# Attention groups written out instead of looped, with the first two heads' probabilities turned wholly on TensorE

**Profile.** The page is one execution under the profiler, slowest core; times in us unless marked ns, Lnnn a source line. Parts: engine busy times, 40 slices in busy tenths (PEclk is TensorE's granted clock), DMA queues, the critical chain, the costliest instruction groups (busy, mean ns, idle before and its releaser), DMA issues.

```text
span 1582.2 us, 22807 instructions
## 1 busy us (share of the span) xinstructions
PE 1539.9 (97%) x7260; PEld 1257.2 (79%) x7260; DVE 1025.0 (65%) x2071; ACT 769.4 (49%) x1480; POOL 696.1 (44%) x624
## 2 busy tenths in 40 slices
PE   9989999999999999999999899999999999999998
PEld 7767887787878788888877678877878778888886
DVE  7867777777776463445567777776777675535534
ACT  6565565555555442232446655554555554332321
POOL 4534544444443263453444544443552451742632
PEclk9999999999999999999999999999999999999999
DMA  5013322332221120220230233322332210210201
GB/s 199 32 59 126 103 90 100 111 103 84 96 90 41 54 81 14 67 66 14 86 135 17 94 104 111 117 81 84 116 109 81 67 67 27 80 54 27 66 0 53
DMA packets 95343, 122.81 MB, mean 78 GB/s; under 512 B 5648, under 2 KB 63504, under 8 KB 95120
## 3 DMA queue, kind: packets, MB, share of 16 engines
q1 hardware_dynamic: 94960, 120.35, 23.1%
q10 hardware_dynamic: 288, 1.31, 0.2%
HBM read 88.08 MB, written 33.55 MB: 77 GB/s over the span
## 4 chain that ended last, share of the span: by engine, by line
PE 66%; POOL 12%; issue 8%; ACT 6%; DVE 6%; DMA 1%; POOLq 0%; DVEq 0%; ACTq 0%; SPq 0%
PE bank L719 44%; PE bank L905 10%; PE bank L868 7%; POOL area L672 4%; POOL prob L661 3%; POOL area L679 3%; PE bank L744 3%; ACT prob L949 2%; DVE prob L1157 1%; PE bank L738 1%; PE bank L827 1%; ACT xn L992 1%; ACT area L972 1%; DVE area L1064 1%; ACT area L967 1%
## 5 line engine op out<-in xcount | busy, mean ns | idle before, releaser
L719 PE MATMUL bank<-xt,area 128*128 128x512 f32 x2304 | 538.2, 390 | 1.8 <-DVE prob L1209 1.4
L719 PE MATMUL bank<-area 128*128 128x512 f32 (+1 forms) x2160 | 523.9, 380 | 3.7 <-DVE area L1064 1.4
L719 PEld LDWEIGHTS bank<-xt,area 128*128 128x128 f32 x2304 | 431.1, 188 | 92.3 <-DVE prob L1209 2.2
L719 PEld LDWEIGHTS bank<-area 128*128 128x128 f32 x2160 | 374.5, 190 | 71.8 <-DVE area L1064 2.3
L661 POOL TENSOR_SCALAR prob<-prob,srec,any_valid 128x512 f32<-128x512 f32 x256 | 213.2, 835 | 398.6 <-DVE srec L1167 395.5
L672 POOL TENSOR_TENSOR area<-raw,area 128x512 fp32r<-128x512 f32 (+2 forms) x136 | 222.3, 1643 | 155.7 <-ACT area L1030 155.2
L868 PE MATMUL bank<-area,v_all 128*128 128x512 f32 x768 | 224.5, 402 | 21.2 <-DVE area L1064 7.8
L1064 DVE TENSOR_TENSOR area<-bank,area 128x512 fp32r<-128x512 f32 x256 | 174.8, 689 | 95.9 <-ACT area L1003 42.9
L949 ACT ACTIVATE prob<-prob,smin 128x512 f32<-128x512 f32 x256 | 184.4, 720 | 75.7 <-DVE smin L1157 74.2
L683 POOL TENSOR_TENSOR area<-prob,area 128x512 fp32r<-128x512 f32 x64 | 110.8, 1763 | 237.6 <-ACT area L1045 237.6
L1209 DVE TENSOR_TENSOR prob<-bank,xn 128x512 f32<-128x512 f32 x64 | 44.3, 691 | 255.3 <-ACT xn L1034 252.8
(11 more groups left out here) (86 smaller groups left out, 1350.1 us busy)
## 6 DMA issues: line engine op xcount, KB each, us to landing
blocks<-turned SPq DMA_DIRECT2D x112, 256.0 KB, 2.0
area<-blocks SPq DMA_DIRECT2D x112, 256.0 KB, 2.9
raw<-in_L_ffn_w_gate_up SPq DMA_DIRECT2D x32, 512.0 KB, 3.5
raw<-in_L_xattn_Wqk SPq DMA_DIRECT2D x16, 640.0 KB, 4.6
raw<-in_L_xattn_Wo SPq DMA_DIRECT2D x16, 512.0 KB, 3.6
raw<-in_L_ffn_w_down SPq DMA_DIRECT2D x16, 512.0 KB, 3.6
raw<-in_x_cols SPq DMA_DIRECT2D x8, 512.0 KB, 6.6
x<-in_x SPq DMA_DIRECT2D x4, 1024.0 KB, 8.1
```

Of the source, the lines that this page charges most:

```text
L719: last = nc.tensor.matmul(dst, w, m, start=(k, i) == (0, 0), stop=(k, i) == (len(pairs) - 1, 2))
```

**Timings so far.**

- time, median of 3 runs: 1582.4 us (1581.63 to 1583.71)
- the profiled execution: its own time, its span: 1584.03 us, 1582.2 us
- TensorE (PE) busy: 1539.9 us, 97%
- VectorE (DVE) busy: 1025.0 us, 65%
- ScalarE (ACT) busy: 769.4 us, 49%
- GpSimd (POOL) busy: 696.1 us, 44%
- chain that ended last, shares: PE 66%, POOL 12%, issue 8%, ACT 6%, DVE 6%
- VectorE's block turning, L1182: 112 times, mean 1085 ns
- TensorE's waits at PV, L868: for L1064 (VectorE) 7.8 us, L679 (GpSimd) 7.6 us, L1174 (VectorE) 3.2 us

**Task.**

```python
q = (text_hidden @ Wq).reshape(B, T_text, N_HEADS, HEAD_DIM).transpose(0, 2, 1, 3)
k = (vision_tokens @ Wk).reshape(B, T_vis, N_KV_HEADS, HEAD_DIM).transpose(0, 2, 1, 3)
v = (vision_tokens @ Wv).reshape(B, T_vis, N_KV_HEADS, HEAD_DIM).transpose(0, 2, 1, 3)
...
scores = jnp.einsum('bhtd,bhsd->bhts', q, k) / scale
scores = jnp.where(mask, scores, -jnp.inf)
attn = jax.nn.softmax(scores, axis=-1)
...
out = jnp.einsum('bhts,bhsd->bhtd', attn, v)
out = out.transpose(0, 2, 1, 3).reshape(B, T_text, N_HEADS * HEAD_DIM)
return out @ Wo
```

**Patch.** Groups 2 to 5 are written out by a Python loop on all engines, and on SyncE's queue the groups 0 to 5. In the first two heads of each pair all four blocks of probabilities are turned on TensorE, and the order of steps in these heads is another one; the steps TZ for the first head, at the end of the layers before, are gone. SyncE waits for the fourth head's blocks (k = 3) before it loads the next weights, and for the eighth's before the other two loads. In the odd group the first output product of the group before (Y) stands ahead of the last two products with V, and the splits of WK and WV stand in the second head, behind its first scores.

```diff
--- before.py
+++ after.py
@@ -108,17 +108,21 @@
         xt[1][0], xt[1][1], fc[0][3], st[0][3], xt[1][2], xt[1][3], ("K", 1), fc[1][0], st[1][0], ("LN", 0), ("WQ", 0),
         ("WQ", 1), fc[1][1], st[1][1], fc[1][2], st[1][2], xt[0][0], xt[0][1], fc[1][3], st[1][3], xt[0][2], xt[0][3],
         ("Q", 0, 0), ("LN", 1), ("V", 0, 0), s[0][0][0], s[0][0][1], ("Q", 0, 1), ("V", 0, 1), xt[1][0], n[0][0][0], s[0][0][2], xt[1][1],
-        n[0][0][1], s[0][0][3], xt[1][2], n[0][0][2], n[0][0][3], xt[1][3], ("V", 1, 0), ("TZ", 0, 0), ("TZ", 0, 1),
+        n[0][0][1], s[0][0][3], xt[1][2], n[0][0][2], n[0][0][3], xt[1][3], ("V", 1, 0),
     ]
 
 
-def head(b, h, ahead, g0, g1, g2, g3, g4, g5, turn=True):
+def head(b, h, ahead, g0, g1, g2, g3, g4, g5, brought, turn):
+
 
 
     *ahead, odd = ahead
-    t, v = [("T", b, h, j) for j in range(NT - TURNED)], [("PV", b, h, j, odd) for j in range(NT)]
+    t, v = [("T", b, h, j) for j in range(NT)], [("PV", b, h, j, odd) for j in range(NT)]
     s, n = [("S", *ahead, i) for i in range(NT)], [("RS", ahead[1], ahead[0], i) for i in range(NT)]
     tz = [("TZ", ahead[1], q) for q in range(TURNED)] if turn else []
+    if not brought:
+        return [t[0], s[0], t[1], s[1], *g0, v[0], t[2], n[0], s[2], *g1, v[1], t[3], n[1], s[3], *g2, n[2], v[2], n[3],
+                *g3, *tz, v[3], *g4, *g5]
     return [t[0], s[0], t[1], s[1], *g0, v[0], n[0], s[2], *g1, v[1], n[1], ("TD", 0), s[3], ("TD", 1), n[2], *g2,
             n[3], ("TL", 0), ("TL", 1), *tz, *g3, v[2], *g4, v[3], *g5]
 
@@ -131,10 +135,11 @@
     k1 = [] if first else [("K", 1)]
     v1 = [[], []] if odd else [[] if first else [("V", 1, 0)], [("V", 1, 1)]]
     v0, wv = ([[("V", 0, 0)], [("V", 0, 1)]], [("WV",)]) if odd else ([[], []], [])
-    o = head(0, 0, (0, 1, odd), [], k1, v1[0], [("Q", 1, 0)], v1[1], [*yp[0], ("WK",), *wv])
-    o += head(0, 1, (1, 0, odd), [], yp[1], yp[2], [("Q", 1, 1)], [("WQ", 0)], [*yp[3], ("WO", 0)])
-    o += head(1, 0, (1, 1, odd), [("WO", 1)], [("WQ", 1), ("K", 0)], [y[0][0]], [("Q", 0, 0)], [], [y[0][1]])
-    o += head(1, 1, (0, 0, odd), [], v0[0], [y[0][2]], [("Q", 0, 1)], v0[1], [y[0][3]], turn)
+    early, late = (yp[0], []) if odd else ([], yp[0])
+    o = head(0, 0, (0, 1, odd), [], k1, [*v1[0], *early], [("Q", 1, 0)], v1[1], late, not first, not first)
+    o += head(0, 1, (1, 0, odd), [("WK",), *wv], yp[1], yp[2], [("Q", 1, 1)], [("WQ", 0)], [*yp[3], ("WO", 0)], not first, True)
+    o += head(1, 0, (1, 1, odd), [("WO", 1)], [("WQ", 1), ("K", 0)], [y[0][0]], [("Q", 0, 0)], [], [y[0][1]], True, True)
+    o += head(1, 1, (0, 0, odd), [], v0[0], [y[0][2]], [("Q", 0, 1)], v0[1], [y[0][3]], True, turn)
     return o
 
 
@@ -265,12 +270,12 @@
         self.base = {k: outer[k] + per.get(k, 0) * (trips - 1) for k in outer}
 
 
-PER_TWO = total_moves(group_order(False, False) + group_order(False, True))
 PER_CHUNK = total_moves(mlp_order(False, False))
 PIECES = 2 * 2 + 6 * CHUNKS
 W_TWO = 11
 W_STEPS = 4 * W_TWO
-TURNS = (GROUPS - 1) * 2 * HPG
+HEADS = GROUPS * 2 * HPG
+BROUGHT = HEADS - 2 * HPG - 2
 
 
 def build(nc, x_in, xt_in, ctxt_in, mask_in, wqk0_in, bqk0_in, w0t_in, b0_in,
@@ -418,10 +423,8 @@
             for pair in range(PAIRS):
                 steps(opening_order() if pair == 0 else crossing_order(), pair)
                 steps(first_layers_order(pair == 0) + group_order(True, False) + group_order(False, True), pair)
-                with eng.Fori(1, GROUPS // 2 - 1) as g:
-                    before = cnt.loop(eng.snap(g - 1), PER_TWO)
+                for _ in range(1, GROUPS // 2 - 1):
                     steps(group_order(False, False) + group_order(False, True), pair)
-                cnt.after_loop(before, PER_TWO, GROUPS // 2 - 2)
                 steps(group_order(False, False, False) + last_group_order() + mlp_order(True, False), pair)
                 with eng.Fori(1, CHUNKS - 1) as c:
                     before = cnt.loop(eng.snap(c - 1), PER_CHUNK)
@@ -509,7 +512,8 @@
 
             def turn_blocks(pair, k, n):
 
-                turns, heads = n + pair * TURNS, n + pair * GROUPS * HPG * 2
+
+                turns, heads = n + (pair * BROUGHT - 2), n + pair * HEADS
                 for q in range(TURNED):
                     sp.wait_ge(turn_done, turns * TURNED + (q + 1))
                     stand(sp)
@@ -521,6 +525,27 @@
                     stand(sp)
                     sp.dma_start(across[q][1].bitcast(F32).rearrange("q (a n) -> q a n", a=4),
                                  blocks[k][q].rearrange("a q n -> q a n")).then_inc(turn_landed[q], 16)
+
+            def two_groups(pair, two, w_base, first):
+
+                split, n = two * W_TWO + w_base, two * 8
+                for k in range(2 if first else 0, 4):
+                    turn_blocks(pair, k % 2, n + k)
+                sp.wait_ge(w_split, split + 8)
+                stand(sp)
+                load_wo(two, 1)
+                sp.wait_ge(w_split, split + 9)
+                stand(sp)
+                load_qk(two + 1, 0)
+                load_v(two + 1)
+                for k in range(4, 8):
+                    turn_blocks(pair, k % 2, n + k)
+                sp.wait_ge(w_split, split + 14)
+                stand(sp)
+                load_wo(two + 1, 0)
+                sp.wait_ge(w_split, split + 15)
+                stand(sp)
+                load_qk(two + 1, 1)
 
             for pair in range(PAIRS):
                 w_base, base = pair * W_STEPS, pair * PIECES
@@ -570,32 +595,12 @@
                 load_wo(0, 0)
                 sp.wait_ge(w_split, w_base + 4)
                 load_qk(0, 1)
-                with sp.Fori(0, GROUPS // 2 - 1) as two:
-                    split = sp.snap(two * W_TWO + w_base)
-                    n = sp.snap(two * 8)
-                    for k in range(3):
-                        turn_blocks(pair, k % 2, n + k)
-                    sp.wait_ge(w_split, split + 8)
-                    stand(sp)
-                    load_wo(two, 1)
-                    sp.wait_ge(w_split, split + 9)
-                    stand(sp)
-                    load_qk(two + 1, 0)
-                    load_v(two + 1)
-                    for k in range(3, 7):
-                        turn_blocks(pair, k % 2, n + k)
-                    sp.wait_ge(w_split, split + 14)
-                    stand(sp)
-                    load_wo(two + 1, 0)
-                    sp.wait_ge(w_split, split + 15)
-                    stand(sp)
-                    load_qk(two + 1, 1)
-                    turn_blocks(pair, 1, n + 7)
-                for k in range(3):
+                for two in range(GROUPS // 2 - 1):
+                    two_groups(pair, two, w_base, two == 0)
+                for k in range(4):
                     turn_blocks(pair, k % 2, 3 * 8 + k)
                 sp.wait_ge(w_split, w_base + 3 * W_TWO + 8)
                 load_wo(GROUPS // 2 - 1, 1)
-                turn_blocks(pair, 1, 3 * 8 + 3)
                 fw = base + 4
                 sp.wait_ge(w_split, w_base + W_STEPS)
                 for piece in range(3):
```

**Forecast.** In the attention layers the order of matrix products on TensorE, busy 97% of the span, was taken as the limit. The terms -7.9 - 5.0 + 2.8 - 1 = -11 us gave 1571.3 us, range 1566 to 1578.

**After the run.** New time over old: 0.992, so faster.

| | before | after |
|---|---|---|
| time, median of 4 runs | 1582.66 us (1581.63 to 1583.71) | 1569.22 us (1569.09 to 1569.54) |
| ratio to before, 95% interval | | 0.992 (0.9908 to 0.9932) |
| the profiled execution: its own time, its span | 1584.03 us, 1582.2 us | 1569.09 us, 1567.3 us |
| TensorE idle (span less busy) | 42.3 us | 29.4 us |

The changed kernel is 13.4 us faster by the medians. The two profiled executions lie 14.9 us apart in their spans: that of the kernel before, with 1584.03 us, is slower than its other runs.

A forecast was written before the change was run, and what follows sets the result against it.

The forecast's parts named there:

- the jump between the loop's passes: Where the loop's second pass begins: 2.25 us TensorE idle and 1.7 us low clock go in each pair, 7.9 us gained.
- waits in the first two heads of a pair: Last two products with V wait for tiles from memory, 1.56 and 0.93 us; turned on TensorE, 5.0 us gained.
- eight more tiles turned on TensorE: Price in the first two heads: each tile takes 0.35 us to the next product's start, 2.8 us lost.
- the rest: Odd group's reordering and later weight loads act on small waits on GpSimd's halves: 1 us gained.
- VectorE and its neighbours: At the loop's second pass: these engines pay the jump back with empty queues, which idles TensorE 2.25 us.
- the straight code doesn't stall as the jump did: Denies the slower case: straight code stalls elsewhere, weights come late, 16 us added, about 1596 us; slower had chance 0.04.
- turned on TensorE they don't wait: First two heads: the last two products with V lose their waits of 1.56 and 0.93 us, 5.0 us gained.
- a few tenths each: Odd group's reordering and later weight loads: size of the gain on small GpSimd waits, taken as 1 us for them.

**Why the prediction was right.**

The forecast was 1571.3 us by four terms: -7.9 us for the jump between the loop's passes, -5.0 us for waits in the first two heads of a pair, +2.8 us for eight more tiles turned on TensorE, -1 us for the rest. Measured were 1569.22 us, 13.4 us less than before. The direction, the range and the main cause held. One term was mis-sized, and one was nearly right in its sum by parts that it didn't foresee. The small terms made the difference: the three stretches gained 8.2, 1.6 and 4.6 us in the traces, where the forecast had 7.9, 2.2 and 1 us.

**The main cause: the jump back, on VectorE.** Between the two passes of the hardware loop, once in each pair of samples, VectorE had 3.05 us (2.87 us in the second pair) without an instruction and without a wait. The low halves that TensorE needed next stood behind it, so TensorE idled for 2.25 us, and its granted clock was low after it (0.50 to 0.65 of full speed from 314 to 318 us). Timelines of the kernel before (VectorE, then TensorE):

```profile
308.68 0.69 DVE L1202 TENSOR_TENSOR x<-bank,x 128x512 f32<-128x512 f32 x1
312.43 0.69 DVE L1064 TENSOR_TENSOR area<-bank,area 128x512 fp32r<-128x512 f32 x1 [3.05 <-issue]
...
313.17 0.97 PE L868 MATMUL bank<-area,v_all 128*128 128x512 f32 x3 [2.25 <-DVE area L1064]
```

and of the kernel after, at the same step:

```profile
305.78 0.69 DVE L1207 TENSOR_TENSOR x<-bank,x 128x512 f32<-128x512 f32 x1
306.84 0.69 DVE L1069 TENSOR_TENSOR area<-bank,area 128x512 fp32r<-128x512 f32 x1 [0.37 <-ACT area L972]
```

The chain of waits in the kernel before shows where VectorE stood (DVEq is its sequencer, which also works off registers and branches; L421 is the line of the loop):

```profile
308.77 0.07 DVEq L421
308.84 3.46 issue
312.31 0.07 DVEq L421
```

At 308.77 us it compares and jumps back, and its next instruction of any kind, the first of the next pass, starts 3.46 us after the jump. The same distance is 0.23 us for ScalarE and 0.25 us for GpSimd.

The head of work at that place fell from 18.97 to 14.73 us, and from 18.66 to 14.74 us in the second pair, 8.2 us in all; the forecast had 7.9 us. With the loop put back into the changed kernel on all four compute engines it took 1579.0 us; with the loop on VectorE alone 1575.8 us; with the loop on the other three alone 1569.9 us; with two loops of one pass each, which keep the compares but never jump back, 1569.7 us. The waits counted from registers aren't in that last kernel; but VectorE has them in both passes of a loop, and the gap lies between the jump and the first of them. So it is the taken jump and not the loop's bookkeeping. The forecast put it on "VectorE and its neighbours"; it was VectorE alone.

What VectorE did in the gap is likely, not shown: one instruction queue started one transfer early in the gap, at 309.8 us, and another just behind it, at 312.9 us, and with VectorE written out that queue made none there. The Trainium skill says, in "Runtime: NRT & Kernel Launch", section "Instruction fetch mechanics", that instructions are prefetched only in sequence, and that a taken branch to a target outside the small window held makes the engine wait for a fetch. The traces agree: a gap of 3.05 us at the jump with a transfer of that queue in it, and no such gap where a pass ends without a jump. In the kernel after that queue makes 44 transfers, and VectorE has no wait without a cause, so the straight code doesn't stall as the jump did. (Its loop over the MLP's chunks still jumps, where VectorE waits 2.9 to 5.1 us for others again and again, so that a gap could hide behind these waits.) The transfers of the turned blocks filled the DMA engines during the gap (share 0.99 from 311 to 312 us); whether it would be shorter without them was not tried.

**The first two heads: nearly the right sum by other parts.** The forecast said that the last two products with V, once their tiles are turned on TensorE, don't wait. It took the two waits that would go (1.56 and 0.93 us in the first pair), less 0.35 us for each more turned tile: 5.0 - 2.8 = 2.2 us gained. These waits went, and an earlier one of 1.29 us in the first head with them, since another turned tile and the scores behind it gave TensorE work sooner. But the third head got two waits that it hadn't had, 0.98 and 1.07 us. The two shorter heads bring TensorE to the third one before GpSimd has normalised its rows; and there VectorE's two block transposes stand in front of the turned tiles' low halves. VectorE's timeline after:

```profile
115.06 0.69 DVE L1149 SCALAR_TENSOR_TENSOR area<-bank,area 128x512 fp32r<-128x512 f32 x1 [0.32 <-ACT area L1008]
115.82 2.15 DVE L1187 STREAM_TRANSPOSE turned<-prob 128x512 f32<-128x512 f32 x2
117.87 1.27 DVE L1069 TENSOR_TENSOR area<-bank,area 128x512 fp32r<-128x512 f32 x2
```

The product with V starts at 119.29 us, when those low halves are there. In the kernel before VectorE had done the same two transposes at 118.21 us, just after TensorE began the third head at 118.09 us. The first three heads together are 1.6 us shorter in the two pairs. With these heads alone turned through memory again the kernel took 1572.85 us, 2.9 us more than a run made beside it (1569.93 us) and 3.6 us more than the changed kernel. The forecast's 2.2 us lies between the trace's 1.6 us and these. That it came out near is luck in part: the step "turned on TensorE they don't wait" was incomplete, as part of the wait moved one head on, and a wait that the forecast didn't count went too.

**The odd groups: the mis-sized term.** The forecast gave "a few tenths each", 1 us in all, to the reordering. It was worth 4.6 us by the trace, and with the old order alone put back the kernel took 1573.96 us, 4.7 us more (3.6 us more in the two of its four executions that had the full clock). In each of six odd groups TensorE had waited 0.92 us, between the third and the fourth product with V, for GpSimd's low half of a block from memory. The order after puts an output product of six matmuls, which needs nothing new, ahead of both. The page's list of waits had the size: 7.6 us for that line, of which six times 0.92 us lay in these groups. The forecast read the row, used only the part in the first heads, and took the rest for small. The later loads of the weights weren't tried alone; nearly the whole gain lies in the three stretches named here (14.4 of 14.9 us), which leaves little for them.

**What to carry over.**

Look at each engine's timeline at a loop's back edge, not at the loop as a whole: one engine may pay microseconds there while the others' jumps are free, and then it is enough to write out the loop on that engine. When a wait is filled or removed, follow the next heads of work for where it turns up again; and add up all places of a recurring short wait before calling it small, as independent work moved ahead of it gave back 0.7 to 0.8 us of the 0.92 us here, each time.

**What the hardware showed unexpectedly.**

VectorE lost 3.05 us at the jump, while TensorE, ScalarE and GpSimd together jumped for nothing that the time shows (1569.93 against 1569.22 us), though TensorE executes more in a pass. Busy time and instructions of TensorE, its weight loads, VectorE, ScalarE and GpSimd in the kernel before, in the stretch of its loop's first pass (then clock, DMA share, GB/s):

```profile
199.30:308.50 109.20, 107.88 (x522) 87.99 (x521) 81.76 (x177) 62.26 (x131) 50.16 (x51) 1.00 0.32 102
```

TensorE has 522 matmuls and 521 weight loads there, VectorE 177 instructions, ScalarE 131, GpSimd 51. With the register, branch and semaphore instructions, which the trace also holds, there are about 1170, 330, 220 and 140. So the two other engines with a free jump have the shorter passes, but TensorE has by far the longest. One thing bears on it: the trace has a second instruction queue, which made 5 transfers between 301 and 434 us in the kernel after, and none in this stretch in the kernel before, where it holds the loop's second pass. It made 54 transfers in all with every engine written out and with VectorE alone looped, and 46 or 47 wherever the other three were looped. That their second pass needed nothing fetched is an inference from this, and which of the three the queue serves isn't shown.

A short idle time can cost TensorE its clock, and needn't. After 2.25 us without work, and one piece of work more, the granted clock in the kernel before was at 0.50, the lower of the two levels (windows of 1 us):

```profile
311.00:312.00 1.00, 0.00 (x0) 1.00 0.99 287
...
315.00:316.00 1.00, 1.00 (x4) 0.50 0.00 0
316.00:317.00 1.00, 1.00 (x4) 0.50 0.00 0
317.00:318.00 1.00, 1.00 (x4) 0.65 0.00 0
```

Idle times of 0.83 and 1.04 us, close together between the two pairs, were followed by a low clock in the trace with the loop put back, which lost 1.7 us there, and in that with VectorE alone looped (0.66 and 0.77 over 3 us each), and by the full clock in those of the kernels before and after, at the same instructions. The kernels with VectorE's jump also spread more (1576.05 to 1580.62 us with four engines looped, 1574.82 to 1580.05 us with VectorE alone) than the changed kernel's (1569.09 to 1569.54 us). The mean clock of each execution goes with it: 0.998 and 0.999 in the three fastest of the first (to 1577.00 us) and 0.996 in its slowest, 1.000 in the two fastest of the second (1574.82 and 1575.05 us) and 0.996 in its slowest, 1.000 in all of the changed kernel. Where in an execution the clock was lost is known only for the one that was traced.
